# Reordering TensorE's queue around one unit of a bidirectional state-space scan

## The diff under test

On TensorE, the spreads for pairs 16 to 18 (and the drives to 19) are put ahead of unit 1's last sums, of `project(0)`, and of `conv_z(3)` and `conv_x(3)`; `conv_z(2)` and its matmul of zeros go ahead of the sums of pairs 10 and 11; the fill matmul of pair 14 goes. Earlier in unit 1, `deltas(11)` comes after two more sums. In units 2 to 4 the sums run at odd pairs and the gate and the skip one pair later; in unit 5's first pair, `drives` comes ahead of the sums. On GpSimd, unit 1's first `drive_product` comes one pair sooner.

```diff
--- before.py
+++ after.py
@@ -278,7 +278,7 @@
         def gate_at(u):
 
 
-            return 3 if u == 1 else 1
+            return 3 if u == 1 else 2 if u < NU - 1 else 1
 
         def last_unit(c):
             return max(k for k in range(NU) if UNITS[k][1] == c)
@@ -481,7 +481,7 @@
                         finish_delta(u + 1)
                     if j == 4 and 1 < u < NU - 1:
                         delta_x(u + 1)
-                    if j == 1:
+                    if j == (0 if u == 1 else 1):
                         drive_product(u, 0)
                     if j == (3, 1, 4, 4, 4, 4)[u] and len(pool_pairs(u)) > 1:
                         drive_product(u, 1)
@@ -1168,9 +1168,9 @@
             turn(1)
             sums(2)
             sums(3)
-            deltas(J + 3)
             sums(4)
             sums(5)
+            deltas(J + 3)
             conv_x(2, SIDE)
             sums(6)
             sums(7)
@@ -1188,12 +1188,23 @@
             c_rows(2)
 
             spreads(J + 7, J + 8)
+            conv_z(2)
+            keep_clock(J + 8)
+
+            spreads(J + 8, J + 9)
             sums(J + 2)
             sums(J + 3)
-            conv_z(2)
-            keep_clock(J + 8)
+
+            spreads(J + 9, J + 10)
             project(0)
-            for J in range(PAIRS + 6, END):
+            sums(J + 4)
+            sums(J + 5)
+
+            spreads(J + 10, J + 11)
+            conv_z(3)
+            conv_x(3, SIDE)
+
+            for J in range(2 * PAIRS + 1, END):
                 u, j = divmod(J, PAIRS)
                 if J + 2 < END:
                     for _ in range(fill(u, j)):
@@ -1201,10 +1212,14 @@
                     if (u, j) in ((NU - 1, 0), (NU - 1, 4)):
 
                         deltas(J + 2)
+                        if j == 0:
+                            keep_side(u - 1)
+                            drives(J + 3)
                         sums(J - 2)
                         sums(J - 1)
-                        keep_side(u - 1 if j == 0 else u)
-                        drives(J + 3)
+                        if j > 0:
+                            keep_side(u)
+                            drives(J + 3)
                     elif J + 3 < END and not by_pool(J + 3):
                         spreads(J + 2, J + 3)
                     else:
@@ -1216,7 +1231,10 @@
                         b_rows(u + 1)
                 if j == gate_at(u):
                     skip(u)
-                if J % 2 == 0 and (u, j) not in ((NU - 1, 0), (NU - 1, 4)):
+                if u < NU - 1 and j % 2:
+                    sums(J - 3)
+                    sums(J - 2)
+                if u == NU - 1 and j in (2, 6):
                     sums(J - 2)
                     sums(J - 1)
                 if u + 1 < NU:
```

## The computation

```python
def mamba_mixer(x, ...):
    xh, z = jnp.split(x @ in_proj.T, 2, axis=-1)
    xc = silu(causal_conv4(xh) + conv_b)
    dt, Bm, Cm = jnp.split(xc @ x_proj.T, [DT_RANK, DT_RANK + D_STATE], axis=-1)
    delta = softplus(dt @ dt_w.T + dt_b)
    dA = exp(einsum('bld,dn->lbdn', delta, -exp(A_log)))
    dBu = einsum('bld,bln,bld->lbdn', delta, Bm, xc)
    h = scan(lambda h, a, b: a * h + b, dA, dBu)          # along l
    y = einsum('lbdn,bln->bld', h, Cm) + xc * Dp
    return (y * silu(z)) @ out_proj.T
h = h + fwd_block(norm(h)) + flip(bwd_block(flip(norm(h))))
```

## The kernel as it stood

| | before |
|---|---|
| median of 3 runs | 243.31 us |
| the profiled execution, its time | 243.11 us |
| its span on the slowest core | 240.2 us |
| TensorE busy | 219.7 us, 92% |
| VectorE busy | 208.5 us, 87% |
| GpSimd busy | 163.5 us, 68% |
| ScalarE busy | 146.5 us, 61% |

### Its profile

The page is one execution under the profiler, slowest core; times in us unless marked ns, Lnnn a source line. Parts: engine busy times, 40 slices in busy tenths (PEclk is TensorE's granted clock), DMA queues, the critical chain, the costliest instruction groups (busy, mean ns, idle before and its releaser), DMA issues.

```text
span 239.5 us, 3316 instructions; the slowest of 8 cores (238.1 to 240.2 us)
## 1 busy us (share of the span) xinstructions
PE 219.7 (92%) x985; PEld 84.1 (35%) x985; DVE 208.5 (87%) x259; ACT 146.5 (61%) x297; POOL 163.5 (68%) x93
## 2 busy tenths in 40 slices
PE   7899899999999996997999999999989899999970
PEld 3452325324322231432343323333233244334640
DVE  6428989989999696478999999999999999999993
ACT  2347333999588871569845695449849267466530
POOL 3510047496376999966999899989999597773101
PEclk9999999999999999999999999999999999999996
DMA  6679744100344304441014440344214200000003
GB/s 127 214 200 293 223 55 57 26 0 3 32 49 56 40 7 49 56 49 16 4 17 49 56 51 6 41 53 53 32 18 48 25 0 0 0 1 4 0 0 66
DMA packets 7448, 12.43 MB, mean 52 GB/s; under 512 B 1956, under 2 KB 2212, under 8 KB 7432
## 3 DMA queue, kind: packets, MB, share of 16 engines
q1 hardware_dynamic: 7136, 11.37, 29.1%
q10 hardware_dynamic: 296, 0.86, 1.2%
HBM read 6.07 MB, written 0.39 MB: 27 GB/s over the span
## 4 chain that ended last, share of the span: by engine, by line
PE 58%; DVE 16%; ACT 12%; issue 7%; DMA 3%; POOL 2%; DVEq 0%; SPq 0%
PE psum L830 57%; ACT psum L644 4%; DVE states L1404 3%; DVE states L1538 3%; DVE states L1447 3%; DMA front<-in_first 3%; POOL front L435 2%; DVE states L1533 2%; ACT L599 2%; ACT x_sq L532 1%; ACT soft L614 1%; ACT L608 1%; ACT delta L618 1%; PE psum L876 1%; DVE x_sq L1505 1%
## 5 line engine op out<-in xcount | busy, mean ns | idle before, releaser
L644 ACT ACTIVATE psum<-psum,a_neg 128x512 f32<-128x512 f32 x96 | 60.0, 659 | 34.5 <-PE psum L830 34.0
L830 PE MATMUL psum<-delta,pick 32*128 32x512 f32 x192 | 66.1, 632 | 0.4 <-DVE gamma L1447 0.2
L435 POOL TENSOR_TENSOR front<-gamma,c_all 128x1024 f32<-128x1024 f32 x24 | 56.2, 2358 | 7.5 <-DVE gamma L1447 5.3
L435 POOL TENSOR_TENSOR front<-states,c_all 128x1024 f32<-128x1024 f32 x19 | 44.7, 2359 | 14.2 <-PE psum L830 3.9
L1404 DVE TENSOR_TENSOR states<-psum,b_all 128x1024 f32<-128x1024 f32 x37 | 44.7, 1208 | 8.3 <-issue 7.2
L830 PE MATMUL psum<-du,pick 32*128 32x512 f32 x148 | 49.3, 631 | 1.9 <-DVE states L1404 1.5
L1447 DVE TENSOR_TENSOR_SCAN states<-psum,states 128x512 f32<-128x512 f32 x38 | 46.0, 1248 | 1.1 <-ACT psum L644 0.8
L830 PEld LDWEIGHTS psum<-delta,pick 32*128 32x128 f32 x192 | 20.9, 183 | 36.1 <-issue 31.5
L1447 DVE TENSOR_TENSOR_SCAN gamma<-psum,gamma,states 128x512 f32<-128x512 f32 x24 | 29.1, 1263 | 0.1
L830 PE MATMUL psum<-front,ssm_weights 128*32 128x512 f32 x176 | 25.6, 604 | 2.1 <-POOL front L435 1.9
L450 POOL TENSOR_TENSOR u_drive<-u_drive,b_all 128x1024 f32<-128x1024 f32 x11 | 25.9, 2356 | 0.5 <-DMA u_drive<-du 0.5
(11 more groups left out here) (159 smaller groups left out, 313.7 us busy)
## 6 DMA issues: line engine op xcount, KB each, us to landing
u_drive<-du SPq DMA_DIRECT2D x22, 256.0 KB
gamma<-in_gamma_t SPq DMA_DIRECT2D x8, 512.0 KB, 10.1
ssm_weights<-in_pack_ssm ACTq DMA_DIRECT2D x1, 708.0 KB, 9.1
front<-in_first SPq DMA_DIRECT2D x1, 504.0 KB, 6.3
ffn_weights<-in_pack_ffn SPq DMA_DIRECT2D x1, 360.0 KB, 12.3
out<-x_rms SPq DMA_DIRECT2D x1, 256.0 KB, 2.7
mix_weights<-in_pack_mix ACTq DMA_DIRECT2D x1, 128.5 KB, 3.3
resid<-in_txt SPq DMA_DIRECT2D x1, 128.0 KB, 3.1
```

Source lines behind the costliest of these rows:

```text
L435: g_.tensor_tensor(y_part(J), states_of(d, 2 * j, 2), c_all[:, u % 2, :].rearrange("p (o t) -> p o t", o=1).to_broadcast([P, 2, CH]), ALU. ...
L644: a.activation(o[:, :], o[:, :], ACT.Exp, scale=a_neg[:, n:n + 1]).then_inc(decay_done, 1)
L830: return t_.matmul(o, lhsT, rhs, start=start, stop=stop, **kw)
```

## A guess before measuring

VectorE was taken as saturated from 120 to 180 us, so gains had to come from its three gaps ending unit 1 (1.86 + 7.04 + 2.37 = 11.3 us). About 2 us kept: 243.3 - 2.1 = 241.2 us, range 239.0 to 242.9.

## Timing with the edit

Run time went up by 4.3%.

The changed kernel takes 253.75 us (median of 4 runs, 252.42 to 255.13) against 243.17 us beside it: a ratio of 1.0429, 95% interval 1.0392 to 1.0466. The profiled execution took 252.42 us. An execution in which the four cores of one die take over 1% longer than those of the other, at a lower granted clock, is left out of the ratios, and where a profile is of such an execution only the other die is read. All eight cores are later: their spans are 247.7 to 250.6 us, where before they were 238.1 to 240.2 us. TensorE's mean granted clock on them was between 0.979 and 0.992 before and is between 0.952 and 0.972 now.

A forecast was written before the change was run, and what follows sets the result against it.

The forecast's parts named there:

- VectorE has no idle time to give back: From 120 to 180 us VectorE is busy 29.64 of every 30 us; moves in units 2 to 4 gain at most 0.36 each stretch.
- The first gap: End of unit 1: VectorE waits 1.86 us at pair 12 for GpSimd's drive; an earlier drive gains about 1 us.
- The second gap: End of unit 1: VectorE waits 7.04 us for pair 17's spread; now early, but most of 4 us is lost again.
- The gate's wait of 2.37 us: VectorE's third gap at the end of unit 1, shrinking to about 1 us as ScalarE's session starts a little sooner.
- The carried 2 us: About 2 us of the 11.3 us of gaps, kept by the end of pair 19, carried to the end by saturated VectorE.
- its way to a slower kernel: Later conv_z(3) delays pair 17's decays, the session and unit 3's delta: about 244 us; chance of slower 0.08.

## Looking back

### Why the prediction was wrong

**What was forecast.** 241.2 us, a gain of 2 us, with 0.08 for slower; the kernel takes 253.75 us.

**Main cause.** In TensorE's queue, which runs in order, the change puts work that other engines need behind work that has to wait, and in two of the three places that pay for it TensorE's idle time brings its granted clock down to 0.50. These two were run alone against the kernel before: the new order at the end of unit 1 took 247.77 us (ratio 1.0169, about 4.1 us), and unit 5's first drives ahead of its sums took 247.83 us (1.0163, about 4.0 us). The third is units 2 to 4: their later gates alone took 244.96 us (1.0048, about 1.2 us), and putting the sums back from odd to even pairs in the changed kernel brought it from 253.75 us (ratio 1.0429) to 250.22 us (1.0273). The odd sums were not run alone. These costs aren't exactly additive, as the time is that of the slowest of eight cores.

**"VectorE has no idle time to give back, so moving sums and gates in units 2 to 4 is worth little": this step failed.** It was read as a bound on both sides, and it bounds the gain only. A saturated engine can still be made to wait. Units 3 and 4 went from 26.85 to 28.55 us each: with the sums back at even pairs they took 27.50 us, and with nothing but the later gate 27.52 us, so the odd sums cost 1.05 us and the later gate 0.65 us a unit. The sums of 1.07 us stand ahead of the convolutions and spreads that ScalarE waits for, both for its decays and for its session (the SiLUs with two table loads); at the unit's second pair the sums stand behind the raw delta, which waits for the session. With the sums put ahead of the raw delta, the gate's wait of 1.72 us went, but a wait of 1.44 us for the decays took its place and the unit stayed at 28.25 us.

**Unit 5's first pair was left out of the sum.** The diff swaps drives and sums there. The drives wait for VectorE's products; before, the sums filled that time. Alone the swap makes TensorE idle 1.71 us, its clock falls to 1.2 GHz, and the gate waits 1.96 us for sums that take 1.94 us instead of 1.07.

**The first gap, VectorE's wait of 1.86 us at pair 12, put at about 1 us of gain: right as a mechanism, about half the size.** The drive a pair sooner removed it, and pair 12 starts 1.96 us sooner. The forecast kept only part of it, as the products of pair 16 wait for unit 2's delta times x; these came 0.40 us sooner on core 0 and 0.63 us on core 4.

**The second gap, VectorE's 7.04 us ahead of the products of pair 17, whose gain was to be lost for the most part to ScalarE's queue behind the gate copy of unit 3 (which waits for that unit's gate convolution): right as a mechanism, mis-sized.** The forecast's times were read from core 4, where they came out as follows: the copy of the projection, put near 96 us, at 97.93; the scans of pair 16, put near 97, at 99.01; the decays of pair 17, put near 103.2, at 107.53. So the 0.2 us by which these decays were to be late became 4.55 us. One part is the fallen clock: with three matmuls of zeros in the idle time the clock stayed at 1.00, the gate copy came 1.79 us sooner, and the kernel took 251.66 us, so it was worth 2.1 us there. The prediction followed only who waits for whom and held every matmul at its length before. The gap itself already had the clock in it: core 4's was 0.83 from 90 to 100 us before the change, while on core 0, at 1.00, the gap was 5.34 us. With unit 3's gate convolution ahead of the spreads, the wait at pair 17 went altogether, and in one run four cores whose clock held (4 to 7) started unit 3 1.5 to 3.8 us sooner than before the change. So the gain at this place was there to be had; the order that was run did not bring it. The prediction named this convolution as its way to a slower kernel and priced it at about 244 us; the new order at the end of unit 1 alone took 247.77 us.

**The gate's wait of 2.37 us, put at about 1 us because the session was to start sooner: this failed too.** On core 4 the session's first table load came at 109.94 us, before at 107.36, and the gate waits 2.25 us, now for TensorE's sums.

**The carried 2 us** had nothing to carry: unit 3 started 5.48 us late on core 0.

The Trainium skill (TensorE: Matmul & The Clock Gate, the table at its head) has ScalarE, VectorE and GpSimd take their work strictly in order, and TensorE nearly so, with weight loads pulled ahead. This case agrees: ScalarE sat 6.28 us on one copy with the decays of the next pair behind it.

What stays open is why the later gate alone costs 0.65 us a unit: VectorE waits 0.47 us for decays and 0.45 us at products behind it, instead of 0.27 us at the gate, but no run took apart what brings these waits. Nor is it shown how much of the cost of unit 5's swap is the wait and how much the clock.

### What to carry to other kernels

When work is moved in an in-order queue, write down for each piece both what it waits for and who waits for it, on every engine, also where the rows show an engine with no idle time: a full engine limits the gain of a move, not its loss. Don't put a piece that waits ahead of one that could run: in two places of this kernel the idle time cost once as a wait and again as a lower TensorE clock, at which the work behind it took nearly twice as long (sums of 1.94 us instead of 1.07). When one wait is removed, look whether another of nearly the same length ends at the same place before counting the gain.

### What the runs showed of the hardware that was not expected

Before the clock fell at the end of unit 1 on core 0, TensorE had idled 1.54 and 1.20 us with the spread of pair 18 between; the granted clock was then 0.50 from 102 to 112 us, a stretch in which TensorE was busy 8.93 us of 10. With zeros in those idle times it was 1.00 there on all eight cores. With nothing but unit 5's swap of drives and sums, one wait of 1.71 us, up to 189.04 us, came before a stretch at 0.50 (190 to 195 us).

It was not the same on every core: in one run of the kernel with the gate convolution first, spans went from 240.4 us at a mean clock of 0.992 to 251.5 us at 0.951, for the same program. As the time is that of the slowest core, one such core is enough: in the four runs of that kernel that enter its ratio, the shortest span was 240.3 to 245.9 us and the longest 249.1 to 251.5 us. The time at 1.2 GHz can be estimated from the medians of clock and span over all cores, in twelve runs of the kernel before and four of the changed one: (1 - 0.984) x 2 x 239.75 = 7.7 us before, (1 - 0.958) x 2 x 249.1 = 20.9 us after the change.
